# Softmax sums moved to VectorE, the second shift to GpSimd, and a new step order in a three-layer attention pipeline

## What was changed

On VectorE the sum of the first softmax's exponentials is taken in one reduction over 64 keys per head; the three halving additions on GpSimd, their tiles and their semaphore go, and the next first shift into the same `E` waits for that reduction. The second shift (minus the maximum) moves from VectorE to GpSimd, at lag 3, between the distances and the decay product. The two score banks and the copy of the scores stay. The order inside a step changes on TensorE, ScalarE, VectorE and GpSimd, and the dense jobs get other parts.

```diff
@@ -49,15 +49,31 @@
 
 PARTS = 3
 SCHEDULE = {
-    1: [("acc", 0, -1, 0), ("acc", 0, -1, 1), ("acc", 0, -1, 2)], 2: [("ff2", 0, -1, 0)], 3: [("attT", 1, -1, 0)],
-    4: [("var", 0, -1, 2)], 5: [("proj", 1, -1, 0)], 7: [("key", 1, 0, 0)],
-    8: [("value", 0, 0, 0), ("value", 1, 0, 0)], 9: [("var", 1, -1, 1), ("attT", 2, -2, 0)], 10: [("proj", 2, -2, 0)],
-    13: [("var", 2, -2, 1)], 16: [("key", 2, -1, 0)], 17: [("value", 2, -1, 0), ("ff1", 2, -2, 0)],
-    19: [("acc", 2, -2, 0), ("ff1", 2, -2, 1)], 20: [("ff1", 2, -2, 2)], 21: [("ff1", 2, -2, 3)],
-    22: [("acc", 2, -2, 1)], 23: [("acc", 2, -2, 2)], 24: [("ff2", 2, -2, 0)],
-    25: [("attT", 0, 0, 0), ("var", 2, -2, 2)], 26: [("proj", 0, 0, 0)],
-    28: [("var", 0, 0, 1)], 29: [("key", 0, 1, 0)], 32: [("ff1", 0, 0, 0)], 33: [("ff1", 0, 0, 1)],
-    34: [("ff1", 0, 0, 2), ("ff1", 0, 0, 3)],
+    0: [('acc', 0, -1, 0)],
+    1: [('acc', 0, -1, 1)],
+    2: [('acc', 0, -1, 2), ('ff2', 0, -1, 0), ('attT', 1, -1, 0)],
+    4: [('var', 0, -1, 2)],
+    6: [('value', 0, 0, 0)],
+    7: [('proj', 1, -1, 0)],
+    9: [('key', 1, 0, 0), ('attT', 2, -2, 0)],
+    10: [('var', 1, -1, 1)],
+    11: [('proj', 2, -2, 0)],
+    14: [('var', 2, -2, 1)],
+    15: [('value', 1, 0, 0)],
+    17: [('value', 2, -1, 0), ('ff1', 2, -2, 0)],
+    18: [('key', 2, -1, 0), ('ff1', 2, -2, 1)],
+    19: [('acc', 2, -2, 0), ('ff1', 2, -2, 2)],
+    20: [('acc', 2, -2, 1)],
+    21: [('ff1', 2, -2, 3)],
+    22: [('acc', 2, -2, 2)],
+    24: [('ff2', 2, -2, 0)],
+    25: [('var', 2, -2, 2)],
+    26: [('attT', 0, 0, 0)],
+    27: [('proj', 0, 0, 0)],
+    29: [('var', 0, 0, 1)],
+    31: [('key', 0, 1, 0)],
+    32: [('ff1', 0, 0, 0)],
+    35: [('ff1', 0, 0, 1), ('ff1', 0, 0, 2), ('ff1', 0, 0, 3)],
 }
 NORMED = ("proj", "ff2")
 ORDER = [job for part in sorted(SCHEDULE) for job in SCHEDULE[part]]
...
...
@@ -522,9 +536,9 @@
                 jobs(i, PARTS * r)
                 stage(i, r, 3, logitsT)
                 jobs(i, PARTS * r + 1)
+                jobs(i, PARTS * r + 2)
                 stage(i, r, -1, scores)
                 stage(i, r, 0, causal)
-                jobs(i, PARTS * r + 2)
                 stage(i, r, 3, weighted)
 
             rounds(pe, step)
@@ -674,18 +688,18 @@
                         inverse_deviation(i, layer, c, which)
 
             def step(i, r):
+                jobs(i, PARTS * r)
                 stage(i, r, 2, roots)
+                stage(i, r, 2, decays)
                 stage(i, r, 1, keep_raw)
-                jobs(i, PARTS * r)
-                stage(i, r, 2, decays)
                 norms(i, PARTS * r)
                 jobs(i, PARTS * r + 1)
-                norms(i, PARTS * r + 1)
-                stage(i, r, 3, probs)
                 stage(i, r, 0, exp1)
                 jobs(i, PARTS * r + 2)
                 stage(i, r, 1, logs)
                 norms(i, PARTS * r + 2)
+                norms(i, PARTS * r + 1)
+                stage(i, r, 3, probs)
 
             rounds(act, step)
 
...
@@ -744,7 +754,7 @@
                 n = tile_no(i, layer, c, t)
                 dve.wait_ge(max1_done, n + 1)
 
-                after(dve, tree_step, over(n - TB, 1))
+                after(dve, den1_done, n + 1 - TB)
                 nc.vector.tensor_tensor(per_head(E[t][:, 0:H * S]), per_head(psS[t % 2][:]), over_keys(neg1[:, t]),
                                         ALU.add).then_inc(shift1_done, 1)
 
@@ -758,8 +768,8 @@
 
             def den1_of(i, layer, c, t):
 
-                dve.wait_ge(tree_step, over(tile_no(i, layer, c, t), 3))
-                nc.vector.tensor_reduce(den1[:, t], tree[2][:], AX_X, ALU.add).then_inc(den1_done, 1)
+                dve.wait_ge(exp1_done, tile_no(i, layer, c, t) + 1)
+                nc.vector.tensor_reduce(den1[:, t], per_head(E[t][:, 0:H * S]), AX_X, ALU.add).then_inc(den1_done, 1)
 
             def rden1_of(i, layer, c, t):
                 dve.wait_ge(den1_done, tile_no(i, layer, c, t) + 1)
@@ -775,10 +785,6 @@
             def max2(i, layer, c, t):
                 dve.wait_ge(logits_done, tile_no(i, layer, c, t) + 1)
                 nc.vector.tensor_reduce(neg2[:, t], per_head(W[t][:]), AX_X, ALU.max, negate=True).then_inc(max2_done, 1)
-
-            def shift2(i, layer, c, t):
-                dve.wait_ge(max2_done, tile_no(i, layer, c, t) + 1)
-                nc.vector.tensor_tensor(per_head(W[t][:]), per_head(W[t][:]), over_keys(neg2[:, t]), ALU.add).then_inc(shift2_done, 1)
 
             att_parts = psO[:, 0:HP * VW].rearrange("p (g c) -> p g c", g=HP)
 
@@ -842,23 +848,21 @@
                         work(i, place, layer, c, which)
 
             def step(i, r):
-
                 stage(i, r, 1, scan)
+                stage(i, r, 1, den1_of)
+                stage(i, r, 1, rden1_of)
                 stage(i, r, 0, max1)
-                stage(i, r, 1, den1_of)
                 stage(i, r, 0, shift1)
-                stage(i, r, 1, rden1_of)
+                norms(i, PARTS * r + 1, 2, affine)
+                stage(i, r, 4, rden2_of)
+                stage(i, r, 4, attend)
                 norms(i, PARTS * r, 2, scale)
-                stage(i, r, 4, rden2_of)
+                stage(i, r, 2, logits)
                 norms(i, PARTS * r + 1, 2, scale)
+                norms(i, PARTS * r + 2, 2, affine)
+                norms(i, PARTS * r + 2, 2, scale)
                 norms(i, PARTS * r, 2, affine)
-                norms(i, PARTS * r + 1, 2, affine)
-                stage(i, r, 4, attend)
-                stage(i, r, 2, logits)
                 stage(i, r, 2, max2)
-                stage(i, r, 2, shift2)
-                norms(i, PARTS * r + 2, 2, scale)
-                norms(i, PARTS * r + 2, 2, affine)
 
             rounds(dve, step)
 
@@ -913,22 +917,6 @@
                     pool.wait_ge(mask_ready, BT * l + n + 1)
             pool.wait_ge(setup_dve, SETUP_DVE)
 
-            def sums(k):
-
-                half = (32, 16, 8)[k]
-
-                def work(i, layer, c, t):
-                    n = tile_no(i, layer, c, t)
-                    if k == 0:
-                        pool.wait_ge(exp1_done, n + 1)
-                    after(pool, tree_step, n * 3 + k)
-                    if k == 2:
-                        after(pool, den1_done, n)
-                    src = per_head(E[t][:, 0:H * S]) if k == 0 else tree[k - 1][:]
-                    nc.gpsimd.tensor_tensor(tree[k][:], src[:, :, 0:half], src[:, :, half:2 * half], ALU.add).then_inc(tree_step, 1)
-
-                return work
-
             def decayed(i, layer, c, t):
 
                 n = tile_no(i, layer, c, t)
@@ -941,6 +929,10 @@
                 pool.wait_ge(decay_done, n + 1)
                 pool.wait_ge(rden1_done, n + 1)
                 nc.gpsimd.tensor_tensor(per_head(W[t][:]), per_head(W[t][:]), over_keys(rden1[:, t]), ALU.mult).then_inc(dist_done, 1)
+
+            def shift2(i, layer, c, t):
+                pool.wait_ge(max2_done, tile_no(i, layer, c, t) + 1)
+                nc.gpsimd.tensor_tensor(per_head(W[t][:]), per_head(W[t][:]), over_keys(neg2[:, t]), ALU.add).then_inc(shift2_done, 1)
 
             def stage(i, r, lag, work):
                 layer, c, t = at_step(r - lag)
@@ -949,9 +941,7 @@
 
             def step(i, r):
                 stage(i, r, 2, distances)
-                stage(i, r, 1, sums(0))
-                stage(i, r, 1, sums(1))
-                stage(i, r, 1, sums(2))
+                stage(i, r, 3, shift2)
                 stage(i, r, 1, decayed)
 
             rounds(pool, step)
```

More of the change, by code:

```diff
@@ L226, in build @@
         PT = [sb(f"PT{n}", [P, HP, P]) for n in range(2)]
-        tree = [sb(f"tree{n}", [P, H, n]) for n in (32, 16, 8)]
         neg1 = sb("neg1", [P, TB, H])
@@ L276, in build @@
         raw_done = sem("raw_done")
-        tree_step = sem("tree_step")
         den1_done = sem("den1_done")
@@ L732, in _ @@
             dve.wait_ge(setup_pool, KEEP_DONE)
-            def over(n, k):
-                return n * 3 + k
             def max1(i, layer, c, t):
```

## The computation

```python
def attention(q, k, v, src_mask, dam, zero_pad, gammas):
    scores = jnp.einsum('bhqd,bhkd->bhqk', q, k) / math.sqrt(dk)
    sc = jax.nn.softmax(jnp.where(damb, scores, NEG), axis=-1)      # first softmax
    sc = sc * smb.astype(sc.dtype) * damb.astype(sc.dtype)
    distcum = jnp.cumsum(sc, axis=-1)
    disttot = jnp.sum(sc, axis=-1, keepdims=True)
    dist = jnp.sqrt(jnp.clip((disttot - distcum) * pos[None, None], 0.0, None))
    te = jnp.clip(jnp.exp(dist * gamma), 1e-05, 100000.0)
    scores = scores * te
    scores = jnp.where(smb, scores, NEG)
    scores = jnp.where(damb, scores, NEG)
    scores = jax.nn.softmax(scores, axis=-1)                        # second softmax
    return jnp.einsum('bhqk,bhkd->bhqd', scores, v)

def transformer_layer(bmask, query, key, values, apply_pos, p):
    ...
    q2 = concat @ p['oW'].T + p['ob']
    x = layernorm(query + q2, p['ln1_g'], p['ln1_b'])
    if apply_pos:
        ff = jax.nn.relu(x @ p['w1'].T + p['b1']) @ p['w2'].T + p['b2']
        x = layernorm(x + ff, p['ln2_g'], p['ln2_b'])
    return x
```

## Where the time went without the edit

| | |
|---|---|
| time, median of 3 runs | 1269.37 us (1267.48 to 1271.34) |
| the profiled execution: its own time, its span | 1269.45 us, 1267.3 us |
| busy TensorE matmul | 1105.0 us (87%) |
| busy VectorE | 1100.3 us (87%) |
| busy ScalarE | 1003.1 us (79%) |
| busy GpSimd | 904.8 us (71%) |
| granted TensorE clock, mean | 0.96 |
| the chain that ended last, by engine | TensorE 31%, VectorE 24%, issue 15%, ScalarE 14%, GpSimd 9%, DMA 4% |

### Its profile

The page is one execution under the profiler, slowest core; times in us unless marked ns, Lnnn a source line. Parts: engine busy times, 40 slices in busy tenths (PEclk is TensorE's granted clock), DMA queues, the critical chain, the costliest instruction groups (busy, mean ns, idle before and its releaser), DMA issues.

```text
span 1267.3 us, 23594 instructions
## 1 busy us (share of the span) xinstructions
PE 1105.0 (87%) x6654; PEld 512.4 (40%) x6654; DVE 1100.3 (87%) x2041; ACT 1003.1 (79%) x1845; POOL 904.8 (71%) x993
## 2 busy tenths in 40 slices
PE   3677789999899989989898998989999998999866
PEld 3233344444444444444444444444443444444422
DVE  5676999989898998989899998989899898989561
ACT  2566888888888888888888888888887888888652
POOL 4655978877776877867777787777787687878260
PEclk8779999999999999999999999999999999999977
DMA  5000010100010000000000010001000001000000
GB/s 125 13 17 17 20 25 9 34 17 25 20 30 17 17 27 15 25 23 27 17 26 24 8 32 18 25 18 32 17 20 23 15 25 25 27 18 18 5 13 8
DMA packets 25112, 28.89 MB, mean 23 GB/s; under 512 B 10564, under 2 KB 12532, under 8 KB 25076
## 3 DMA queue, kind: packets, MB, share of 16 engines
q1 hardware_dynamic: 20424, 26.89, 7.9%
q10 hardware_dynamic: 4652, 1.57, 0.7%
HBM read 10.87 MB, written 4.98 MB: 13 GB/s over the span
## 4 chain that ended last, share of the span: by engine, by line
PE 31%; DVE 24%; issue 15%; ACT 14%; POOL 9%; DMA 4%; SPq 2%; DVEq 0%; POOLq 0%; ACTq 0%
POOL tree L928 7%; PE psJ L506 6%; DVE W L756 5%; PE psS L427 5%; DVE neg L777 4%; DVE W L773 4%; PE psJ L497 4%; ACT vx L627 3%; DMA xT<-in_x 3%; DVE E L748 3%; DVE neg L741 3%; PE psO L453 2%; PE psJ L470 2%; PE psT L382 2%; POOL W L943 2%
## 5 line engine op out<-in xcount | busy, mean ns | idle before, releaser
L928 POOL TENSOR_TENSOR tree<-tree 128x128 f32<-128x128 f32 (+1 forms) x384 | 306.6, 799 | 30.1
L936 POOL TENSOR_TENSOR W<-W,decay 128x512 f32<-128x512 f32 x192 | 243.8, 1270 | 75.1 <-DVE W L756 75.1
L756 DVE TENSOR_TENSOR_SCAN W<-E,keep 128x512 f32<-128x512 f32 x192 | 279.0, 1453 | 5.2 <-ACT E L578 5.2
L928 POOL TENSOR_TENSOR tree<-E 128x256 f32<-128x256 f32 x192 | 150.5, 784 | 157.9 <-ACT E L578 156.3
L943 POOL TENSOR_TENSOR W<-W,rden 128x512 f32<-128x512 f32 x192 | 200.1, 1042 | 50.2 <-DVE rden L766 47.1
L427 PE MATMUL psS<-kx,kh 128*64 128x512 f32 x768 | 214.6, 638 | 0.0
L578 ACT ACTIVATE E<-E 128x512 f32<-128x512 f32 x192 | 120.5, 628 | 68.2 <-DVE E L748 67.9
L589 ACT ACTIVATE W<-W,small 128x512 f32<-128x512 f32 x192 | 138.4, 721 | 38.1 <-POOL W L943 36.5
L382 PE MATMUL psT<-identf,W 128*128 128x128 f32 x768 | 124.9, 287 | 40.9 <-DVE W L781 40.9
L773 DVE SCALAR_TENSOR_TENSOR W<-psE,raw 128x512 f32<-128x512 f32 x192 | 130.7, 681 | 30.6 <-ACT psE L601 30.3
L453 PEld LDWEIGHTS psO<-vx,PT 128*64 128x64 f32 x3072 | 107.9, 140 | 112.7 <-issue 92.8
(11 more groups left out here) (105 smaller groups left out, 1630.6 us busy)
## 6 DMA issues: line engine op xcount, KB each, us to landing
kx<-kh SPq DMA_DIRECT2D x384, 32.0 KB, 1.9
xT<-in_ctx SPq DMA_DIRECT2D x16, 256.0 KB, 2.6
xT<-in_x SPq DMA_DIRECT2D x16, 256.0 KB, 2.6
out<-outT SPq DMA_DIRECT2D x16, 256.0 KB, 2.0
skew<-hidden ACTq DMA_DIRECT2D x1, 768.0 KB
hT<-skew ACTq DMA_DIRECT2D x2, 384.0 KB, 5.6
kx<-in_L_xattn_w SPq DMA_DIRECT2D x1, 512.0 KB, 4.2
w1T<-in_L_xattn_w SPq DMA_DIRECT2D x1, 512.0 KB, 5.7
```

Source lines behind the costliest of these rows:

```text
L756: nc.vector.tensor_tensor_scan(W[t][:, ::-1], E[t][:, 1:H * S + 1][:, ::-1], keep[:, BMASK[layer]][:, ::-1], 0.0, ALU.add, ALU.mult).then_ ...
L928: nc.gpsimd.tensor_tensor(tree[k][:], src[:, :, 0:half], src[:, :, half:2 * half], ALU.add).then_inc(tree_step, 1)
L936: nc.gpsimd.tensor_tensor(W[t][:], W[t][:], decay[:, layer], ALU.mult).then_inc(decay_done, 1)
```

## Expected

VectorE was taken as the tightest engine, TensorE close behind; of a net 53 us freed on VectorE about 35 would reach the end, none counted from new places: 1269 - 35 = 1234 us, range 1203 to 1275.

## Measured

The edit cost 6.3% of the run time.

The changed kernel takes 1349.71 us (median of 4 runs, 1349.28 to 1352.83), against 1270.05 us for the kernel before in the same comparison: a ratio of 1.0635, 95% interval 1.0612 to 1.0659. It is slower by about 80 us.

The account below looks back on a forecast made before the run.

Parts of the forecast that it names:

- I count no gain from the new places.: Dense jobs: spreading the values set against making layer 1's key in the step of its first scores; no gain counted.
- the late key: TensorE waits for layer 1's key; with the slower GpSimd shift, some 2 us more in each of 16 groups.
- From busy time to the end: VectorE to kernel end: of 53 us freed, about 35 reach the end, since TensorE takes over.
- the tightest engine: VectorE, busy 140.74 us in a steady 150, with TensorE close behind at 137.63.
- the 53 us: VectorE net: second shift (144.9 us) and small sum (39.7) go, a 128x512 sum priced at 131.8 comes.
- The price of the shift on GpSimd: Second shift on GpSimd, priced by the like-shaped multiplication at 200.1 us, 1.04 us each.
- The way to the other side: GpSimd shift delays TensorE's transposes and late key makes it wait; ends near 1300 us; chance of slower 0.16.
- the other half: Shift on GpSimd, 1.04 us against 0.755 on VectorE, lengthens the way to TensorE's transposes.

## Afterwards

### Why the prediction was wrong

**The main cause.** The kernel became slower because of the new step orders (of TensorE, ScalarE and VectorE) and the new parts (the places of the dense jobs in the schedule), not because of the two moves of work (the first sum to VectorE, the second shift to GpSimd). With the moves alone it took 1256.21 us; orders and parts together added 94 us and made it 1349.71; the kernel before took 1267 to 1270 us in every comparison. Of the 80.8 us by which the profiled span grew, TensorE, on which 54% of the chain lies, idled for 61.9 (162.3 to 224.2, span less busy) and was busy for 18.9 at a lower mean granted clock (0.945 against 0.96). All four corners, each with the two moves:

| | old parts | new parts |
|---|---|---|
| old step orders | 1256.21 us | 1416.78 us |
| new step orders | 1326.87 us | 1349.71 us |

Each piece costs by itself. Added alone to the kernel with the moves, TensorE's new order cost 98 us, ScalarE's 86, VectorE's 38, the new parts 161. Together they cost 94, far less than the 382 of the sum, so the pieces partly mend each other: the parts that cost 161 us under the old orders cost 23 under the new ones, and the orders that cost 71 us under the old parts save 67 under the new ones. So the 94 us cannot be shared out among the pieces. Nor does any run have the new orders and parts without the moves: whether the old split of work would bear them better was not tested.

**The step that failed: "I count no gain from the new places."** The prediction looked at the new places of two kinds of jobs (the values and the key of layer 1), set their net at zero, and did not price the step orders at all. Orders and places together were the largest term, 94 us. In this kernel each engine runs its instructions in the order of its own step, so the place of an instruction decides what waits behind it. In the changed kernel TensorE runs all jobs of a step ahead of the next tile's scores, and VectorE's first maximum waits 167.3 us for them, 28.8 before and 66.6 with the moves alone; the late key is a part of this, as 131.5 us were left with the key put back. ScalarE makes the probabilities last, and the weighted sums on TensorE wait 44.8 us for them, 2.8 before. With only TensorE's order changed beside the moves, under the old parts, the first wait was 194.2 us and the time 1353.82; with only ScalarE's, the second was 76.7 us and the time 1341.87. That the two orders make these waits is shown by those runs; how much of the time each wait costs in the changed kernel is not.

**From busy time to the end.** The prediction took VectorE for the tightest engine, with TensorE close behind, and expected that of some 53 us freed on VectorE about 35 would reach the end. As busy time the 53 us came near: the moved work took 58.1 us off VectorE's rows (144.9 + 39.7 - 126.5), and its busy time fell by 57.5 us. That the total came so near has some luck in it, since the scan, which the prediction did not price, took 31.2 us less as well (279.0 to 247.8), and other terms made up for that; with the moves alone VectorE's busy time fell by 78.2 us. The step from there to the end failed. The two moves alone gave 12 us, not 35, as VectorE was idle for 64.7 us more. In that kernel the transposes on TensorE waited 69.1 us for the shift, 40.9 before, and VectorE waited 66.6 us for scores, 28.8 before: the freed time turned into waits on both sides. In the changed kernel VectorE's idle time (span less busy) rose by 138.3 us, as much as its wait for scores (138.5).

**The price of the shift on GpSimd**, some 200 us in the prediction, was too low. Taken from the like-shaped multiplication, 1.04 us, it measured 1.68 us in the mean (322.7 us in all, not 200.1). The multiplication kept its 1.04 us; most shifts start while VectorE runs its scan, and those took 1.89 us or more. This term was mis-sized by 123 us of GpSimd's time, and still the moves alone made the kernel faster.

**The way to the other side** was named as a longer way to the transposes and the late key of layer 1, which is made in the very step whose scores need it: some 2 us in each of 16 groups, near 1300 us. The late key was real: TensorE's wait for its copies rose from 7.0 to 67.3 us. With the key of layer 1 and its projection put back the kernel took 1327.94 us, 22 us less than 1349.71, so the key explains about a quarter of the loss. The transposes' wait for the shift, the other half, fell from 40.9 to 7.4 us in the changed kernel: something else was later still.

**A repair by one order failed too.** With TensorE's old order put back into the changed kernel the time rose to 1469.31 us: ScalarE takes jobs at the head of its step and idled for 186.6 us before its squares (of the norms), 64.7 in the changed kernel, since those jobs now stood on TensorE behind scores whose wait for the key's copies rose from 67.3 to 136.7 us. With TensorE's new order under ScalarE's old one, ScalarE idled for 189.8 us before its copy of the scores; in the changed kernel, where that copy stands later in the step, for 63.8. That this is how the two orders mend each other fits both numbers; no run changes the copy's place alone, so it is argued. Nor was, under the old parts, any pair of the three orders run, so how the 71 us of the three together split is open.

### What to carry to other kernels

In a pipeline of queues that run in order, the order of a step is a cost of its own: before an instruction is put ahead of another, ask who waits for the one that is pushed back. Busy time freed on the fullest engine is no gain until the waits have been looked at: with the moves alone 78 us of it gave 12 us, and in the changed kernel 57.5 us of it came with a span longer by 80 us, which the wait in front of VectorE's first maximum told. Orders and job places that were set together are not to be judged, or put back, one at a time: one order put back here cost 120 us more.

### What the runs showed of the hardware

GpSimd's shift and VectorE's scan hold each other up. From 300 to 900 us of the changed kernel, 70 of 93 shifts started while a scan ran and took 1.89 to 2.00 us; the other 23 took 1.04 us each. The 23 scans that started while a shift ran took 1.23 to 1.96 us, by how much of the shift was left; the other 70 took 1.21 to 1.23. One of each, in order of time:

```profile
599.62 1.21 DVE L766 TENSOR_TENSOR_SCAN W<-E,keep 128x512 f32<-128x512 f32 x1
599.78 1.89 POOL L935 TENSOR_TENSOR W<-W,neg 128x512 f32<-128x512 f32 x1 [1.31 <-DVE neg L787]
...
624.03 1.04 POOL L935 TENSOR_TENSOR W<-W,neg 128x512 f32<-128x512 f32 x1 [1.77 <-DVE neg L787]
...
624.20 1.95 DVE L766 TENSOR_TENSOR_SCAN W<-E,keep 128x512 f32<-128x512 f32 x1 [0.25 <-ACT E L592]
```

In both pairs the one that starts second is the longer one. The Trainium skill, page "SBUF — State Buffer", section "SBUF: two separate sides", says that a VectorE operation with two SBUF inputs and a GpSimd operation that reads SBUF take a shared pair of ports as an exclusive lock, held for the whole instruction. The trace agrees: the scan reads two tiles, `E` and `keep`, and the loser's 1.89 or 1.95 us is its own time (1.04 or 1.21) plus most of the other's. It is 0.13 to 0.20 us less than the rest of the other and its own whole time would make, so the hold measured here is a little shorter than the whole instruction.

The kernel before paid this price on VectorE: from 300 to 900 us 91 of its 99 scans started while one of GpSimd's halving additions ran and took 1.34 to 1.75 us, the other 8 took 1.21. With the additions gone the scans of the whole run took 31.2 us less (before, then after):

```profile
L756 DVE TENSOR_TENSOR_SCAN W<-E,keep 128x512 f32<-128x512 f32 x192 | 279.0, 1453 | 5.2 <-ACT E L578 5.2
...
L766 DVE TENSOR_TENSOR_SCAN W<-E,keep 128x512 f32<-128x512 f32 x192 | 247.8, 1290 | 33.3 <-ACT E L592 33.0
```

A long wait on TensorE was mostly followed by a lower clock. TensorE did next to nothing from 661.7 to 665.1 us, waiting for the key's copies; the granted clock was 1.00 in that stretch and 0.55 in the one from 666.8 to 670.4, between the levels of 1.2 GHz (0.5) and 2.4 GHz (1.0) and near the lower. The weighted sums there took 1.07 us, 0.66 in the step before. Of the twelve waits of this kind between 200 and 1100 us, each 3.2 to 3.7 us long, eleven had the clock at 0.5 within 1.5 us of their end; the one that ended at 511 us did not. That the wait lowers the clock is read from this order alone; no run isolates it.

```profile
661.70:665.10 3.40, 0.04 (x1) 0.00 (x0) 0.55 (x2) 2.40 (x5) 2.16 (x2) 1.00 0.21 48
...
666.80:670.40 3.60, 3.60 (x24) 2.34 (x23) 3.31 (x7) 2.31 (x4) 0.00 (x0) 0.55 0.00 0
```

Over the span TensorE's busy time for the same 6654 matmuls rose from 1105.0 to 1123.9 us, with the mean granted clock at 0.945 against 0.96.
